# DLRM tower on eight cores: five instead of seven steps of turns among the picks, the others inside the grams

**Profile.** One profiled execution on the slowest core, in us unless ns is written; L12 is line 12 of the kernel. 1 busy time (PEld: TensorE's weight loads), 2 busy tenths in 40 slices (PEclk: granted clock), 3 DMA queues, 4 the chain that ended last, 5 costly groups with the idle time before them and its releaser, 6 DMA issues.

```text
span 84.3 us, 1276 instructions; the slowest of 8 cores (80.0 to 84.3 us)
## 1 busy us (share of the span) xinstructions
PE 77.0 (91%) x454; PEld 68.5 (81%) x454; DVE 34.8 (41%) x92; ACT 30.1 (36%) x61; POOL 38.0 (45%) x73
## 2 busy tenths in 40 slices
PE   1989999999999999999993399999999979999981
PEld 1867788888888888888882387899999969998960
DVE  1689996495297000000001100238878735212131
ACT  4590000500291053002932220177878867111110
POOL 4588888878767847777044275850000000000000
PEclk9999999999999999999999965999999999999999
DMA  0999317476685786668498332432213116520000
GB/s 20 195 301 257 119 31 266 86 263 134 222 191 211 221 180 193 196 136 293 116 272 216 120 99 64 93 93 93 60 43 101 57 34 153 105 40 0 0 0 0
DMA packets 9044, 11.11 MB, mean 132 GB/s; under 512 B 5636, under 2 KB 6639, under 8 KB 9038
## 3 DMA queue, kind: packets, MB, share of 16 engines
q1 hardware_dynamic: 7870, 8.91, 34.8%
q0 software_dynamic: 1024, 2.10, 13.6%
q10 hardware_dynamic: 144, 0.03, 0.2%
HBM read 10.17 MB, written 0.87 MB: 131 GB/s over the span
## 4 chain that ended last, share of the span: by engine, by line
PE 39%; DMA 28%; POOL 22%; issue 7%; ACT 2%; DVE 0%
DMA rows<-gather_table,idx 25%; POOL rows L406 17%; PE gram_ps L481 16%; PE gram_ps L446 7%; POOL made L403 5%; PE layer_ps L497 5%; PE gram_ps L506 4%; DMA ids_in<-gather_ids 2%; PE layer_ps L491 2%; PE turn_ps L497 2%; PE gram_ps L515 1%; ACT turned L622 1%; ACT gram L603 1%; PE turn_ps L491 1%; PE turn_ps L457 1%
## 5 line engine op out<-in xcount | busy, mean ns | idle before, releaser
L406 POOL DMA_INDIRECT rows<-gather_table,idx x32 | 31.1, 972 | 8.7 <-POOL made L403 8.7
L446 PE MATMUL turn_ps<-one_hot,staged 128*128 128x256 f32 x104 | 25.7, 413 | 0.3 <-DMA staged<-tbl 0.3
L446 PEld LDWEIGHTS turn_ps<-one_hot,staged 128*128 128x128 f32 x104 | 21.6, 210 | 4.0 <-DMA staged<-tbl 0.6
L706 DVE TENSOR_SCALAR one_hot<-id_rows,row_of 128x512 f32<-128x512 f32 x44 | 17.8, 484 | 5.1 <-PE turn_ps L446 4.5
L446 PE MATMUL gram_ps<-one_hot,staged 128*128 128x256 f32 x72 | 17.8, 408 | 0.0
L446 PEld LDWEIGHTS gram_ps<-one_hot,staged 128*128 128x128 f32 x72 | 14.6, 206 | 2.3
L622 ACT COPY turned<-turn_ps 128x512 f32<-128x512 f32 (+2 forms) x7 | 6.2, 938 | 28.0 <-PE turn_ps L446 22.4
L481 PE MATMUL gram_ps<-turned 128*123 128x108 f32 x128 | 14.4, 272 | 0.6 <-ACT turned L622 0.6
L481 PEld LDWEIGHTS gram_ps<-turned 128*123 128x123 f32 x128 | 14.0, 188 | 0.9 <-ACT turned L622 0.7
L603 DVE COPY gram<-gram_ps 27x108 f32<-27x108 f32 x32 | 11.2, 349 | 5.0 <-PE gram_ps L481 3.4
L603 ACT COPY gram<-gram_ps 27x108 f32<-27x108 f32 x32 | 11.0, 344 | 3.4 <-PE gram_ps L481 3.0
(11 more groups left out here) (40 smaller groups left out, 31.9 us busy)
## 6 DMA issues: line engine op xcount, KB each, us to landing
staged<-tbl SPq DMA_DIRECT2D x6, 512.0 KB, 4.2
staged<-tbl SPq DMA_DIRECT2D x4, 640.0 KB, 4.4
wp<-w_pairs SPq DMA_DIRECT2D x3, 234.0 KB
rows<-gather_table,idx POOLq DMA_INDIRECT x32, 4.1
wd<-w_dense SPq DMA_DIRECT2D x2, 256.0 KB, 6.6
w2s<-w SPq DMA_DIRECT2D x4, 128.0 KB
gram_scratch<-gram SPq DMA_DIRECT2D x2, 169.0 KB
gram_scratch<-gram SPq DMA_DIRECT2D x1, 253.5 KB
```

The source lines that it names most:

```text
L406: nc.gpsimd.indirect_dma_start(rows[:, g, :], None, gather_table, bass.IndirectOffsetOnAxis(idx[:, g:g + 1], 0),).then_inc(gathered[g], 16)
L446: last = nc.tensor.matmul(ps[:, at * samples:(at + 1) * samples], staged[j % STAGES][0:pick_rows[j], t, :], one_hot(k)[0:pick_rows[j], t, ...
L706: last = nc.vector.tensor_scalar(one_hot(k)[0:tall, t], id_rows[0:tall, j0:j0 + count, :], row_of[tiles][0:tall, t:t + 1], None, ALU.is_equal)
```

**Timings so far.**

| what | value |
|---|---|
| median of 3 runs | 85.44 us (85.06 to 86.47) |
| profiled execution, time / span of core 0, the slowest | 86.08 us / 84.3 us |
| spans of cores 0 to 7 | 84.3, 82.3, 84.0, 80.9, 80.0, 84.2, 83.3, 83.2 us |
| granted clock of cores 0 to 7 | 0.98, 1.0, 0.98, 1.0, 1.0, 0.997, 0.98, 0.979 |
| PE busy / ACT busy / DVE busy / POOL busy, core 0 | 77.0 / 30.1 / 34.8 / 38.0 us |
| ScalarE's copies of a bank into `turned` (L622), two groups | 938 and 1021 ns mean |
| copies of a gram unit (L603), two on each of ScalarE and VectorE | 344 and 349 ns mean of one |

**Task.**

```python
e = stack([tbl_f[ids[:, f]] for f in range(26)], axis=1)      # (2048, 26, 128), f32
sd = einsum('bfd,bd->bf', e, x)                               # x: dense features (2048, 128)
ss = einsum('bfd,bgd->bfg', e, e)
pairs = ss[:, iu, ju]                                         # upper triangle, 325 pairs
h = concatenate([x, sd, pairs, x], axis=1)                    # (2048, 607)
h = maximum(h @ W_top1 + b_top1, 0)                           # 512
h = maximum(h @ W_top2 + b_top2, 0)                           # 256
y = h @ W_top3                                                # (2048, 1)
```

**Change tried.** Two numbers of one tuple:

```diff
-TURNS_AFTER = (0, 2, 1, 2, 1, 1)
+TURNS_AFTER = (0, 2, 1, 1, 1, 0)
```

**Effect.** New time over old: 1.042, so slower.

The changed kernel took 89.0 us (median of 4 runs, 88.36 to 89.76) where the kernel before took 85.95 (4 runs): a ratio of 1.042, 95% interval 1.030 to 1.053. It is slower. In a later job, on a chip whose kernel before took 87.59 us, the ratio was 1.020 (1.009 to 1.032). Ratios leave out executions in which one die ran slower than the other or the time lay well above the fastest, so they are not quite the quotients of the medians.

The account below looks back on a forecast made before the run. TensorE was taken to bound the stretch: on core 0, 5.2 us earlier less 2.0 for turns, then about 3 idle for the store, ending the grams at 69.5 instead of 70.0; forecast 85.8 us, between 84.1 and 87.3.

Parts of the forecast that it names:

- The gain: On core 0, grams beginning 5.2 us earlier, less 2.0 us for two steps of turns inside them: 3.2 us.
- The terms behind unit 10 in that sum: Core 0's grams after unit 10 starts near 62: 6 units at 0.86, 0.9 of turns, 1.1 of waits; end about 69.5.
- The way to the other side: Gathers land early enough that the store is out by 55, so unit 8's wait vanishes: 83.2 us.
- the old wait: TensorE's wait for gather 23 between the last two picks, 2.60 us on core 0; core 4 had none.

**Why the prediction had the main wait and missed the time.**

The main cause of the measured loss is the wait for the store of `gram`, together with the slow matmuls behind it. With `gram` made large enough for all samples, so that no copy waits for a store, the changed kernel took 87.26 us, 1.003 times the time before (0.995 to 1.010), where unedited it took 1.042 and 1.020 times in two jobs. The same room in the kernel before moved nothing clear of the noise (0.993, 0.984 to 1.002). On core 5, the slowest in the first profile, the grams (TensorE's products of a sample's rows, in 16 units of 16 samples) began 3.8 us earlier. Then TensorE waited 3.33 us ahead of unit 10 and lost 2.1 us more at half the clock, and the span rose from 84.2 to 86.7 us.

- *The change takes away the wait for gather 23 and the slow pick behind it, and the grams begin about 5 us earlier on core 0.* Right: they began at 50.17 instead of 54.98, and between 49.2 and 51.6 on all cores.
- *The two moved steps of turns cost 0.43 and 0.56 us each in the grams.* Right: where nothing else held it, TensorE waited 0.55 to 0.57 us for each.
- *The store can't free `gram` in time, so ScalarE's copy of unit 8 is held, the emptying of t5 (the first moved step of turns) behind it, and unit 10, which needs t5, waits about 3 us.* Right as a chain: 1.3 to 3.3 us on seven of the eight cores in the first profile (0.56 on core 1), and 2.7 to 5.3 on cores 0 to 3 in another profile of the same kernel. With the first store moved ahead of two weight pieces that wait fell to 0.55 to 0.57 us on three of the four cores whose increments came in time. For core 0, on which it was worked out, the hit is in part luck: unit 10 began at 62.24 where about 62 was forecast, but the weight pieces were out by 56.5 there. What held the store until 57.47 was the late increment of unit 3 (see below), and TensorE, itself late, idled 1.34 us and not 3. The terms behind unit 10 in that sum also add up to 69.1, not to the 69.5 that it has; the grams ended at 70.1.
- *The gain is thus given back: core 5 ends near 84.5 us, a halved clock adds up to 1.2, in part hidden, and the slowest core ends within tenths to one microsecond above before.* Wrong; this is the step that failed. Core 5 ended at 86.7. From unit 10's start to unit 14's it took 8.0 us (62.65 to 70.61) where core 4, at full clock, took 5.9 (59.95 to 65.85): the halved clock cost 2.1 us and nothing of it was hidden, since ScalarE's copies wait for TensorE's units there. In the sum it should have stood as a term of 2 us, not as a margin. Core 5 had run at full clock in the kernel before (0.997), so all of it was new. That term is nearly all of the 2.2 us by which core 5 missed. About 1 us more lies between the forecast of 85.8 and the measured 89.0: the forecast started from a median (85.44) 0.6 us below the profiled execution, and the time outside the span grew by 0.5. The slowest cores of the four runs had granted clocks of 0.96 to 0.98.
- *Not in the prediction at all:* the semaphore increments by which TensorE announces finished units to ScalarE and VectorE came late on the four cores of one die, by up to 5 us (units 1 to 4 on core 1). In the kernel before, three cores had such a burst too, ending at 53.9 to 58.3 us, but there the grams had begun at 51 to 54, so at most 0.84 us of waiting for a bank came of it. Begun at 49 to 51, the same stretch cost up to 3.33 us, and 1.7 us more of slow matmuls behind it. It is the likely reason that no gain was left even with the store's wait away: with the last four gathers (GpSimd's indirect loads of table rows) left out as well, no increment was late, and the ratio went from 1.003 to 0.979 (0.970 to 0.987), on another chip and with work missing. No run took the late increments away and left the store's wait, so what each costs alone is not separated: core 1, held by the increments and hardly by the store, came to 86.3 us in the first profile.
- The way to the other side, a store that is out by 55 us, came true on one core in the first profile, core 4 (issued at 54.94). It still waited 1.5 us ahead of unit 10, 1 more than the usual 0.56, and its span rose by 1.9 us where 1.4 had been forecast for a core without the old wait.

So the change moved TensorE out of one wait, for a gather, into two that the old order had mostly hidden behind it: a buffer that a store must first free, and increments that come late until the gathers are out. The slowest of eight cores shows the worse of the two.

**What to carry to other kernels.**

When work is moved earlier, follow each buffer that it writes to whatever frees it, and follow that one's queue as well: a store behind weight loads that wait for gathers is as late as the gathers. Count an idle gap of TensorE and the slow matmuls behind it as one term: here 0.8 us more behind gaps of 1.82 and 2.19 us, and 2.1 us more behind 3.33. A step that fills the next chunk should not stand behind a copy that can be held by a DMA.

**What the runs showed of the hardware.**

- While GpSimd's gathers were still going out, increments of TensorE reached ScalarE and VectorE up to 5 us late and then 0.09 us apart, on the cores of one die in an execution: cores 0 to 3 in five profiles, 4 to 7 in two (in one of these, that of the kernel before, core 7 was only 0.37 us late). The bursts ended 0.6 to 1.9 us behind the issue of the core's last gather. With the last four gathers left out none was late.
- The granted clock fell from full to half behind quite short idles: before, picks took 6.24 us instead of 4.48 behind gaps of 1.14 and 0.44 us (core 6), but 4.55 behind 1.27 us (core 1); after, it fell behind 3.33 us (core 5), and for about 3 us behind 2.19 and 1.82 us (cores 7 and 2), but not behind 1.73 us (core 6). On cores 7 and 2 the first unit behind the gap still ran at full clock (1.11 us), and the fall came 1.2 us or a little more after the gap.
- From its issue until the waiting copy ran, the store of 64 samples took 2.9 to 4.1 us, and once 5.3 (core 7, with the store ahead of the weight pieces).
